# Row maxima of head attention kept in PSUM instead of SBUF for six of eight batches

### Which function is being tuned?

```python
# head attention, per token: 16 heads of width 8
q, k, v = ...                                     # (B, T, H, Dh), from xn
att = jnp.einsum('bthd,btgd->bthg', q, k) / jnp.sqrt(jnp.float32(Dh))
att = jax.nn.softmax(att, axis=-1)                # row maxima, subtraction, exp, sum
s = jnp.einsum('bthg,btgd->bthd', att, v).reshape(B, T, D) @ Wout + bout
# mixture of experts: top 2 of 8, slots of fixed capacity
fc1 = jax.nn.gelu(jnp.einsum('ech,ehf->ecf', xt, moe_w1))
fc2 = jnp.einsum('ecf,efh->ech', fc1, moe_w2).reshape(T, H)
x = x + s * _silu(h1 + moe_out)
```

### What does the change do?

The six batches 0, 3, 4, 5, 6 and 7 write their row maxima into the first 64 columns of the PSUM bank that holds their queries, and subtract them from there. Batches 1 and 2 keep theirs in the SBUF tile `hmax`. Since the bank is now read until the subtraction is done, `q_read`, which TensorE calls before it writes the bank again, also waits for that subtraction (`row_diff`) in the six batches.

```diff
+MAXIMA_IN_SBUF = (1, 2)
...
+            def maxima(s):
+
+                return hmax[:, s % 2] if s in MAXIMA_IN_SBUF else bank[Q_BANK[s]][:, 0:TT * H]
+
             def differences(s):
+                top = maxima(s)
...
-                own(V.tensor_reduce(hmax[:, s % 2], src, AX_X, ALU.max))
-                V.tensor_tensor(src, src, hmax[:, s % 2].unsqueeze(2).broadcast_to([P, TT * H, H]), ALU.subtract).then_inc(W["row_diff"], 1)
+                own(V.tensor_reduce(top, src, AX_X, ALU.max))
+                V.tensor_tensor(src, src, top.unsqueeze(2).broadcast_to([P, TT * H, H]), ALU.subtract).then_inc(W["row_diff"], 1)
...
                 pe.wait_ge(W["q_read"], sum(1 if i in POOL_SCORES else 2 for i in range(s + 1)))
                 wait_past(pe, "q_copied", sum(i in POOL_SCORES for i in range(s + 1)))
+                if s not in MAXIMA_IN_SBUF:
+                    pe.wait_ge(W["row_diff"], s + 1)
```

More of the change, by code:

```diff
@@ L661, in differences @@
                     for src, at in parts:
-                        i = V.tensor_reduce(hmax[:, s % 2, at], src, AX_X, ALU.max)
+                        i = V.tensor_reduce(top[:, at], src, AX_X, ALU.max)
                     own(i)
                     for src, at in parts:
-                        i = V.tensor_tensor(rows(score[:, s % 2, at.start * H:at.stop * H]), src, hmax[:, s % 2, at].unsqueeze(2).broadcast_to([P, half, H]), ALU.subtract)
+                        i = V.tensor_tensor(rows(score[:, s % 2, at.start * H:at.stop * H]), src, top[:, at].unsqueeze(2).broadcast_to([P, half, H]), ALU.subtract)
                     i.then_inc(W["row_diff"], 1)
```

### Where does the old version spend its time?

The page is one execution under the profiler, slowest core; times in us unless marked ns, Lnnn a source line. Parts: engine busy times, 40 slices in busy tenths (PEclk is TensorE's granted clock), DMA queues, the critical chain, the costliest instruction groups (busy, mean ns, idle before and its releaser), DMA issues.

```text
span 403.0 us, 5161 instructions
## 1 busy us (share of the span) xinstructions
PE 300.0 (74%) x1734; PEld 237.3 (59%) x1734; DVE 367.4 (91%) x499; ACT 175.8 (44%) x388; POOL 248.8 (62%) x268
## 2 busy tenths in 40 slices
PE   0846989495974473636267999999999999999890
PEld 0744567374663372236156679687779669668740
DVE  4999899979697999999999999999899999996666
ACT  2657383734172721110011667557672756561050
POOL 2397881892000577777773785587797777775271
PEclk9959899797896856959569899999999989999996
DMA  7599980000000111111113943213331321111936
GB/s 198 139 213 199 279 254 2 2 0 1 2 0 0 33 54 48 53 53 55 53 53 103 297 109 115 68 54 100 93 101 46 114 72 54 39 54 48 339 104 182
DMA packets 53719, 38.09 MB, mean 95 GB/s; under 512 B 5497, under 2 KB 50366, under 8 KB 53694
## 3 DMA queue, kind: packets, MB, share of 16 engines
q1 hardware_dynamic: 49086, 28.25, 28.0%
q0 software_dynamic: 4608, 9.51, 7.0%
HBM read 16.55 MB, written 21.20 MB: 94 GB/s over the span
## 4 chain that ended last, share of the span: by engine, by line
DVE 67%; PE 13%; issue 11%; ACT 5%; POOL 2%; DMA 2%; DVEq 0%; POOLq 0%; ACTq 0%
DVE prod L305 13%; DVE prod L297 12%; DVE score L651 12%; PE banks L831 4%; DVE stat L404 3%; DVE score L471 3%; POOL expert_rows L1420 2%; DVE score L638 2%; DVE hsum L675 2%; PE banks L992 2%; DVE hmax L669 2%; DVE prod L493 2%; PE banks L769 1%; DVE xn_all L526 1%; DVE flat L508 1%
## 5 line engine op out<-in xcount | busy, mean ns | idle before, releaser
L1392 POOL DMA_INDIRECT slot_rows<-rows_all,scatter_at x64 | 62.9, 982 | 60.5 <-DVE scatter_at L625 41.3
L1420 POOL DMA_INDIRECT expert_rows<-flat,to_at x80 | 79.8, 998 | 24.8 <-issue 20.9
L305 DVE TENSOR_TENSOR prod<-score,banks 128x2048 f32<-128x2048 f32 x32 | 70.9, 2268 | 3.5 <-PE banks L992 3.5
L992 PE MATMUL banks<-c_identf,prod 128*128 128x128 f32 x512 | 61.0, 282 | 13.2 <-DVE prod L305 13.2
L992 PEld LDWEIGHTS banks<-c_identf,prod 128*128 128x128 f32 x512 | 59.4, 147 | 14.3 <-DVE prod L305 14.3
L1355 POOL TENSOR_TENSOR prod<-rows_all,block_kv 128x64 f32<-128x64 f32 (+3 forms) x64 | 48.6, 794 | 16.1 <-ACT block_kv L1123 16.0
L297 DVE TENSOR_TENSOR prod<-banks,qkv_h 128x2048 f32<-128x2048 f32 x24 | 53.8, 2283 | 0.5
L651 DVE TENSOR_REDUCE score<-prod 128x512 f32<-128x4096 f32 x12 | 53.0, 4420 | 0.4
L962 PE MATMUL banks<-flat 128*128 128x512 f32 (+1 forms) x96 | 38.9, 550 | 4.4 <-ACT flat L1269 2.2
L856 PE MATMUL banks<-wx,qkv_h 128*128 128x128 f32 x192 | 31.8, 330 | 9.2 <-ACT qkv_h L1142 7.7
L831 PE MATMUL banks<-prod,c_identf 128*128 128x448 f32 (+7 forms) x128 | 37.8, 452 | 0.0
(11 more groups left out here) (196 smaller groups left out, 496.1 us busy)
## 6 DMA issues: line engine op xcount, KB each, us to landing
slot_rows<-prod SPq DMA_DIRECT2D x20, 264.0 KB, 7.9
flat<-slot_rows SPq DMA_DIRECT2D x16, 264.0 KB, 3.4
expert_rows<-prod SPq DMA_DIRECT2D x8, 512.0 KB, 6.0
flat<-expert_rows SPq DMA_DIRECT2D x8, 512.0 KB, 9.0
xn_all<-in_x SPq DMA_DIRECT2D x4, 512.0 KB, 4.8
flat<-in_w SPq DMA_DIRECT2D x16, 128.0 KB, 2.2
out<-rows_all SPq DMA_DIRECT2D x7, 256.0 KB, 3.2
expert_rows<-flat,to_at POOLq DMA_INDIRECT x80, 2.2
```

The costliest lines, as they stand in the source:

```text
L305: return eng.tensor_tensor(value_pair(a // 2)[:, a % 2, :].rearrange("p (g h d) -> p g h d", g=H, h=H), p.rearrange("p h g -> p g h").unsq ...
L992: i = M.matmul(head_bank(s, p)[:, a * P:(a + 1) * P], value_pair(p)[:, a % 2, g * D:(g + 1) * D], C["identf"][:], is_transpose=True, start ...
L1392: Q.indirect_dma_start(slots_d, bass.IndirectOffsetOnAxis(ap=scatter_at[:, k, n:n + 1], axis=0), z2x[:, h, s, part], None, element_offset= ...
L1420: Q.indirect_dma_start(expert_d, bass.IndirectOffsetOnAxis(ap=to_at[:, e % 3, a:a + 1], axis=0), ye[:, e % 2, a, :], None).then_inc(ye_out ...
```

### What were the times without the change?

| | |
|---|---|
| median of 3 runs | 403.56 us (402.58 to 483.51) |
| span of the profiled execution | 403.0 us |
| VectorE (DVE) busy | 367.4 us, 91% |
| TensorE (PE) busy | 300.0 us, 74% |
| GpSimd (POOL) busy | 248.8 us, 62% |
| ScalarE (ACT) busy | 175.8 us, 44% |
| chain that ended last, by engine | DVE 67%, PE 13%, issue 11%, ACT 5% |
| from 240 to 360 us: DVE busy | 39.73, 38.22 and 39.66 of each 40 us |
| from 240 to 360 us: PE busy | 38.72, 38.16 and 37.86 of each 40 us |

### Faster or slower?

Change in run time: +2.0%.

The changed kernel takes 411.81 us (median of 6 runs, 408.66 to 414.68) against 404.19 us before: the ratio is 1.0204, with a 95% interval of 1.0158 to 1.0251. It is slower by 2.0%. The ratios here compare only the executions within 1.5% of the fastest of their kernel, the medians take all of them, so the two can differ a little. The profiled execution has a span of 406.7 us against 403.0 us.

The account below looks back on a forecast made before the run. The prediction took TensorE's in-order queue, with VectorE also nearly full, as the bound: 8.9 us of lateness less 1.2 and 1.0 us gave 6.7 us more, hence 410.3 us, with a range of 406.5 to 413.5 us.

Parts of the forecast that it names:

- The stop: Before batch 5's queries, projected from about 236.2 us, TensorE would stand 6.9 us until batch 3's subtraction ends at 243.0.
- The lower clock behind the stop: After the 6.9 us idle time TensorE's matmuls would run at a lower clock, adding 2.0 us: 8.9 us late.
- VectorE's wait for batch 2's value sums: Batch 2's value sums would end near 264 us, not 255.0; VectorE, reading them at 256.4, would stand some 7.5 us.
- The later projections: Query projections of batches 6 and 7 would wait for nothing, as TensorE is then later than VectorE.
- The subtraction of batch 5: Inside GpSimd's products, VectorE's subtraction would take 1.22 us, not 5.60 us, with the maxima in PSUM.
- VectorE's 4.4 us: VectorE's gain at batch 5's subtraction wouldn't help the end, since in the tail it waits 3.54 us for TensorE anyway.
- What TensorE gets back: TensorE would take back 1.2 us from its 0.78 and 0.44 us waits for VectorE; the tail's gate waits absorb another microsecond.

### Why the prediction came out right in size, and which steps missed

The prediction was 410.3 us (406.5 to 413.5); 411.81 us was measured. **The main cause is one wait in TensorE's queue.** Batch 5's queries take over the bank of batch 3, where batch 3's row maxima now lie. TensorE comes to their projection right behind expert 0, finds batch 3's subtraction not done, and stands 8.70 us, with expert 1 and batch 2's value sums behind it. With batch 3's maxima alone moved to PSUM the kernel lost the same 5.8 us behind batch 0's subtraction (256.3 us against 250.5 us); with all waits kept and all maxima left in SBUF it lost 5.8 us as well (414.99 us against 406.69 us); with batch 3 put back into SBUF, or with the projection moved behind expert 1, it lost nothing (ratios 1.000, 0.993 to 1.007, and 0.9968, 0.9898 to 1.0039).

- *The stop, said to be 6.9 us of TensorE.* Confirmed as lateness, though TensorE idled 8.70 us: it had come to the eight matmuls ahead of these queries (batch 3's values) 1.9 us earlier than before, at 231.28 - 150.41 = 80.9 us behind the start of batch 0's subtraction against 235.21 - 152.48 = 82.7 us. The queries begin at 241.04 - 150.41 = 90.6 us after; before, the values that begin at 235.21 us take about 1 us, so the queries began at 236.2 - 152.48 = 83.7 us. The difference is 6.9 us.
- *The lower clock behind the stop, said to be 2.0 us.* A little less: batch 2's value sums begin at 254.23 - 150.41 = 103.8 us against 247.89 - 152.48 = 95.4 us, that is 8.4 us late, so the clock and what else lay there cost 1.5 us (the term was 2.0 us, the two together 8.9 us). The first two groups of matmuls behind the stop took 2.04 and 1.75 us in place of 1.06 and 1.25 us, which is that 1.5 us. The granted clock was 0.61 from 240 to 245 us.
- *VectorE's wait for batch 2's value sums, said to be 7.5 us.* Measured 7.23 us.
- *The later projections, said to wait for nothing.* Right in the changed kernel, and only because TensorE is late there. With batch 3 back in SBUF it stood 2.92 us before batch 6's queries, for batch 4's subtraction, and with batch 5's queries behind expert 1 it stood 3.04 us.
- *The subtraction of batch 5, said to fall to 1.22 us because its maxima are in PSUM.* Right number, wrong cause. In the changed kernel it begins at 303.05 us, and GpSimd's products, inside which it ran before, have ended at 299.3 us. With all maxima in SBUF and the waits kept it took 1.22 us too. Where it does run inside the products (at 304.30 us in 297.87 to 306.87 us, with five batches' maxima in PSUM), it took 1.22 us, against 5.60 us from SBUF before the change: PSUM does what I said, but only in kernels without the delay.
- *VectorE's 4.4 us, said not to help the end.* This step failed. With batch 5 alone in PSUM, 2.5 us of it reached TensorE's value sums of batch 6: TensorE's waits of 0.78 and 0.44 us for VectorE went, and with the first of them a stretch of lower clock. The tail then took 1.7 us back.
- *What TensorE gets back, said to be 1.2 us and another 1.0 us in the tail.* Mis-sized, with the sum nearly right. TensorE is 8.4 us late up to batch 4's value sums and 5.9 us late at batch 6's: (367.31 - 150.41) - (363.53 - 152.48) = 5.85 us. It regains 2.5 us, and the tail absorbs next to nothing (39.5 us from there to the end before, 39.4 us after). What the 1.2 us lacked is clock: before the change TensorE waited 0.78 us for batch 4's normalization, up to 322.82 us, and the matmuls behind that wait ran at a lower clock, as the last section shows. The value sums of batch 6, before and after:

```profile
363.53 7.15 PE L992 MATMUL banks<-c_identf,prod 128*128 128x128 f32 x64
```

```profile
367.31 7.15 PE L1001 MATMUL banks<-c_identf,prod 128*128 128x128 f32 x64
```

- *The rest.* The terms as measured give 5.8 us, and the prediction had 6.7 us. The medians differ by 7.6 us, the fastest executions by 6.1 us (408.66 against 402.58 us). Where what is over 5.8 us arises is not shown, as no trace was taken of an execution near the changed kernel's median; ahead of batch 0's subtraction the traces are scattered by more than that. And some of the closeness is luck: the 1.0 us said to be absorbed in the tail was not there, and some 1.2 us of clock, which the prediction had not seen, stood in for it.

The subtraction took 5.60 us with two inputs in SBUF inside GpSimd's products, and 1.22 us with one of them in PSUM. The collision ended at 297.08 + 5.60 = 302.68 us, 1.1 us behind the end of GpSimd's products at 301.6 us, about the time that the subtraction takes by itself. The Trainium skill, "SBUF — State Buffer", section "Who interferes with whom", has the rule: an instruction of VectorE with two inputs in SBUF contends with one of GpSimd that reads SBUF, under an exclusive lock, and one with at most one input in SBUF, outside VectorE's two-port modes, doesn't. The traces agree with both halves.

### What carries over to other kernels?

Before a buffer is lent to a second user, look at who takes it over, at what time that engine comes to the takeover, and what stands behind it in its queue: five of the six loans here together lost nothing against the kernel before, though one of the five, batch 4's, held TensorE for 2.9 us and used up the gain of another; the sixth, batch 3's, cost 5.8 us because a full engine reached it some 9 us too soon. Moving that one takeover past the work that doesn't need it (here the projection behind expert 1) made it free. A gain on one engine has to be checked against the delays that come with it: here the delay alone had already taken the subtraction out of the collision that PSUM was to avoid.

### What did the runs show of the hardware that I had not expected?

TensorE's clock can fall behind a wait of less than 1 us, with the engine full before and after it. In the kernel before, the timeline of TensorE around batch 4's output projection:

```profile
322.82 1.12 PE L1014 MATMUL banks<-c_bout,c_ones 1*128 1x512 f32 x2 [0.78 <-DVE qkv_h L692]
...
324.86 1.84 PE L856 MATMUL banks<-wx,qkv_h 128*128 128x128 f32 x8
326.49 2.17 PE L955 MATMUL banks<-c_identf,flat 128*128 128x128 f32 x10
```

and the table of stretches there (us, the length, then busy time and instructions of PE, PEld, DVE, ACT and POOL, the granted clock, DMA share and GB/s):

```profile
317.00:322.00 5.00, 5.00 (x43) 4.79 (x41) 4.97 (x4) 2.83 (x10) 3.78 (x5) 1.00 0.62 185
...
325.00:329.00 4.00, 4.00 (x20) 3.71 (x19) 3.97 (x3) 1.92 (x3) 3.17 (x4) 0.58 0.14 49
```

Behind 0.78 us of idle time the granted clock was 0.58 on average from 325 to 329 us (0.50, the lower level, from 325 to 328 us), with TensorE busy all the time. In the changed kernel, where TensorE comes there late and doesn't wait, the clock stayed at 1.00, and the same two groups took 1.06 and 1.25 us:

```profile
330.35 1.06 PE L863 MATMUL banks<-wx,qkv_h 128*128 128x128 f32 x8
331.24 1.25 PE L964 MATMUL banks<-c_identf,flat 128*128 128x128 f32 x10
```

The wait took 0.78 us and the two groups 0.78 and 0.92 us more, 2.5 us in all, of which TensorE lost 2.0 us: the changed kernel is 8.4 us late at batch 4's value sums and 6.4 us at batch 5's. The rest is a wait of 0.36 us for ScalarE behind the second group, which the kernel before doesn't have there.

Whether the wait made the clock fall is not shown. At other places waits of 0.3 to 0.6 us left it at 1.00, and so did a longer one in the tail of the same trace, where TensorE waited 1.28 us for VectorE; the clock was 1.00 from there to its last matmul at 392 us, too:

```profile
376.82 3.71 PE L992 MATMUL banks<-c_identf,prod 128*128 128x128 f32 x32 [1.28 <-DVE prod L305]
```

```profile
360.00:380.00 20.00, 18.00 (x141) 15.72 (x140) 12.64 (x9) 4.10 (x6) 10.27 (x10) 1.00 0.46 152
```

And collisions in SBUF can appear where there were none when a kernel gets faster. With batch 5 alone in PSUM, seven instructions of VectorE in the tail took 1.6 to 1.8 us, against four before. The first two of them, which now fell on GpSimd's, took 1.78 and 1.64 us; before the change they ran after GpSimd's had ended, in 0.68 and 0.69 us:

```profile
380.92 0.68 DVE L705 TENSOR_TENSOR flat<-flat 128x512 f32<-128x512 f32 x1
```
